# A longer clear behind each gather, and a ring of 35 features

### Which function is being tuned?

```python
fm = emb_table[jnp.arange(N_CAT)[None, :], cat_idx]      # 512 x 26 x 128
h = jax.nn.relu(dense_x @ Wd1 + bd1)
h = jax.nn.relu(h @ Wd2 + bd2)
dense = jax.nn.relu(h @ Wdf + bdf)
Z = jnp.concatenate([fm, dense[:, None, :]], axis=1)     # 27 features
S = jnp.einsum('bie,bje->bij', Z, Z)
x = jnp.concatenate([S[:, iu, ju], dense], axis=-1)      # 351 pairs + 128
x = jax.nn.relu(x @ Wt1 + bt1)                           # 1024
x = jax.nn.relu(x @ Wt2 + bt2)                           # 1024
x = jax.nn.relu(x @ Wt3 + bt3)                           # 512
x = jax.nn.relu(x @ Wt4 + bt4)                           # 256
return jax.nn.sigmoid(x @ Wo + bo)
```

### Which lines change?

Each clear writes 384 words per partition instead of 128, and the ring holds 35 features instead of 38. The scratch tile grows by 1,024 bytes per partition; three slots of 512 bytes go.

```diff
-RING = 38
+RING = 35
 
-PAUSE = 128
+PAUSE = 384
```

### What did one profiled run look like?

One profiled execution on the slowest core, in us unless ns is written; L12 is line 12 of the kernel. 1 busy time (PEld: TensorE's weight loads), 2 busy tenths in 40 slices (PEclk: granted clock), 3 DMA queues, 4 the chain that ended last, 5 costly groups with the idle time before them and its releaser, 6 DMA issues.

```text
span 209.5 us, 3964 instructions
## 1 busy us (share of the span) xinstructions
PE 166.8 (80%) x1744; PEld 125.0 (60%) x1744; DVE 63.9 (31%) x90; ACT 49.6 (24%) x82; POOL 128.5 (61%) x215
## 2 busy tenths in 40 slices
PE   3999991226359999895999998799998979999730
PEld 1244430114249888674898875689886659887420
DVE  2044407050054441411443232155222252221210
ACT  2355785130052302110321201132211111110110
POOL 3889889898889888888888888888300000000000
PEclk9999999555555999998799999999999999999995
DMA  3988897699533233234434433333200000000000
GB/s 102 327 224 278 193 239 209 153 311 300 141 49 44 45 46 52 50 53 52 52 50 50 56 44 50 56 49 50 38 0 0 3 3 3 0 0 0 0 0 0
DMA packets 8891, 17.67 MB, mean 84 GB/s; under 512 B 3249, under 2 KB 4529, under 8 KB 8746
## 3 DMA queue, kind: packets, MB, share of 16 engines
q0 software_dynamic: 3328, 6.82, 22.9%
q1 hardware_dynamic: 5546, 10.60, 15.0%
HBM read 17.41 MB, written 0.00 MB: 83 GB/s over the span
## 4 chain that ended last, share of the span: by engine, by line
PE 62%; POOL 16%; issue 7%; DVE 5%; DMA 4%; ACT 3%; DVEq 0%
PE mp L394 22%; POOL rows L280 13%; PE tp L365 12%; PE mp L414 12%; PE gp L342 6%; PE gp L332 4%; PE mp L430 3%; DMA rows<-in_emb,row_of 3%; PE tp L374 3%; POOL pause L285 3%; DVE xb L614 2%; PE tp L354 1%; ACT a2h L511 1%; DVE raw L642 1%; DMA idx<-in_cat_idx 1%
## 5 line engine op out<-in xcount | busy, mean ns | idle before, releaser
L280 POOL DMA_INDIRECT rows<-in_emb,row_of x104 | 104.9, 1008 | 19.6 <-issue 16.2
L332 PE MATMUL gp<-ident,rows 128*128 128x128 f32 x104 | 18.1, 300 | 13.0 <-DMA rows<-in_emb,row_of 13.0
L365 PE MATMUL tp<-xt,w 117*128 117x128 f32 x192 | 26.0, 293 | 1.5 <-ACT xt L503 1.2
L394 PE MATMUL mp<-w2h,a1h 128*128 128x512 f32 x64 | 26.1, 408 | 0.0
L365 PEld LDWEIGHTS tp<-xt,w 117*128 117x128 f32 x192 | 24.6, 207 | 2.4 <-ACT xt L503 1.5
L394 PE MATMUL mp<-w2h,a1l 128*128 128x512 f32 x64 | 25.6, 400 | 0.0
L394 PE MATMUL mp<-w2l,a1h 128*128 128x512 f32 x64 | 25.5, 399 | 0.0
L332 PEld LDWEIGHTS gp<-ident,rows 128*128 128x128 f32 x104 | 13.9, 154 | 17.4 <-DMA rows<-in_emb,row_of 14.9
L285 POOL MEMSET pause<- 128x128 f32 x104 | 23.0, 221 | 0.1
L342 PE MATMUL gp<-zt 128*32 128x27 f32 x1024 | 13.6, 205 | 10.0 <-issue 9.4
L342 PEld LDWEIGHTS gp<-zt 128*32 128x32 f32 x1024 | 11.9, 120 | 13.0 <-issue 11.8
(11 more groups left out here) (59 smaller groups left out, 166.0 us busy)
## 6 DMA issues: line engine op xcount, KB each, us to landing
w<-in_wt SPq DMA_DIRECT2D x13, 512.0 KB, 5.4
rows<-in_emb,row_of POOLq DMA_INDIRECT x104, 3.6
w<-in_wt SPq DMA_DIRECT2D x3, 468.0 KB
bc<-in_rows SPq DMA_DIRECT2D x1, 1024.0 KB, 10.4
wd_sb<-in_wd SPq DMA_DIRECT2D x1, 512.0 KB, 3.6
w1d<-in_wt SPq DMA_DIRECT2D x1, 512.0 KB, 5.7
wdf_sb<-in_wdf SPq DMA_DIRECT2D x1, 128.0 KB, 3.8
out<-probs SPq DMA_DIRECT2D x4, 0.5 KB, 6.8
```

Source lines behind the costliest of these rows:

```text
L280: pool.indirect_dma_start(out=rows[:, n % RING, :], out_offset=None, in_=emb.rearrange("c v e -> (c v) e"), in_offset=bass.IndirectOffsetO ...
L332: last = pe.transpose(gp[:, g % 4, n * P:(n + 1) * P], rows[:, (N_CAT * t + f0 + n) % RING, :], ident[:])
L365: last = pe.matmul(tp[:, m // 4, (m % 4) * P:(m % 4 + 1) * P], w1[0:PC, k, m * P:(m + 1) * P], xt[0:PC, k, :], start=(k == 0), stop=(k == ...
L394: last = pe.matmul(mp[:, h, :], a[:, k, :], w[:, k, cols], start=(k == 0 and part == 0), stop=(k == M1 - 1 and part == 2))
```

### How long did it take before?

| what | value |
|---|---|
| median of 3 runs | 212.38 us (207.89 to 213.4) |
| the profiled execution | 211.62 us, span 209.5 us |
| TensorE busy | 166.8 us, 80% of the span |
| GpSimd busy | 128.5 us, 61% of the span |
| GpSimd in the chain that ended last | 16% of the span |
| mean granted TensorE clock | 0.905 |

### Did it help?

Run time went up by 7.5%.

The kernel with the change takes 229.26 us (median of 10 runs, 223.5 to 232.3) against 210.63 us before (median of 10 runs, 207.89 to 213.4). The ratio is 1.0745 with an interval of 1.0677 to 1.0813, that is 15.7 us of 210.63 (14.3 to 17.1). Six of the changed kernel's ten executions form a second cluster at 229 to 232 us and the other four took 223.5 to 225.1 us; the ratio leaves that cluster out and the median does not, so the two do not match. The profiled execution took 224.93 us with a span of 222.9 us, 13.4 us more than the span before.

A forecast was written before the change was run, and what follows sets the result against it. TensorE was taken to bound the span, transposing only what GpSimd's gathers had landed. Later gathers of 22.5 us, less 3 given back, less 6.9 of slack, made about 12.5 us of new waiting: 224 us, range 217 to 231.

The forecast's parts named there:

- The main cause: GpSimd's gathers: GpSimd paces itself at 1.39 us per feature, so longer clears delay the last tile's features for TensorE.
- The price of the clear: GpSimd's clear behind each gather: 256 more words cost 0.19 to 0.25 us, so the last gather starts 19.7 to 25.3 us later.
- what long gathers give back: GpSimd's gathers: if wider spacing ends the long ones, up to 5.9 us comes back; half was counted, 3 us.
- The slack: Last tile: the last feature lands at about 151.3 us and TensorE uses it at 158.27 us, 6.9 us to spare.
- the sum of 12.5 us: New waiting on TensorE: 22.5 us of later gathers less 3 less 6.9, 7 to 18 us at the bounds.
- Which feature sets the end: Last tile: its last features set the later end; the first tile's share, 5 to 6 us, is contained in that.
- the third tile's layers: TensorE's wait is spread over layers 1 to 3 there, since that tile's later groups have nearly the same slack.

### Why was the prediction right, and where its sum was not?

**The main cause** was named: GpSimd paces the gathers, a longer clear sits inside each period, and the features of the last tile land too late for TensorE. The clear went from 221 to 435 ns, the last gather started 20.0 us later, and TensorE waited 15.3 us more for rows (28.3 against 13.0 us). With the ring cut to 35 and the clears left at 128 words the kernel took 210.57 us, the same as before (ratio 1.0013), so the ring is no part of it that the runs can show. With 129 words written in two clears, and a period of 1.48 us instead of 1.335, it was 4.25% slower: the time behind each gather is the cause, not the words. In the chain of the profiled execution GpSimd's share went from 16% to 60%.

**The price of the clear** held: 0.19 to 0.25 us were forecast for 256 more words, from a one-word clear of 99 ns and a 128-word clear of 194 to 221 ns; 0.214 us were measured (221 to 435 ns). The last gather started 20.0 us later, against 19.7 to 25.3 forecast less what long gathers give back. Of the latter 3 us were counted and 1.9 came (104 gathers of 1008 ns against 990).

**The slack was mis-sized.** The prediction took 6.9 us between the last feature's landing and its use, from one execution, of 211.62 us. In a profiled execution of 209.18 us, with the small ring and short clears, that slack was 3.3 us (transposes at 154.35 us, gather at 147.77, a landing of 3.33), and the rows of the last tile's fourth group of features, out of seven, were 2.5 us early instead of 6.5, because TensorE came there 4.0 us earlier. A part of the 4.0 us is a gap in the first tile's pair products that no releaser explains: 4.76 us in the first of the two executions, 1.45 us in the other.

With 2.5 us the times fit: with 384 words the fourth group's last gather is 17.9 us later, less 2.5 is 15.4 (15.7 measured); with 256 words 9.7 less 2.5 is 7.2 (7.6 measured). With the 6.5 us of the first execution they would be 11.4 and 3.2. Long clears behind the last three tiles alone cost 13.2 us (9.8 to 16.6): 67 clears of 0.214 us less 2.5 is 11.8, and by the start of that gather in the trace, 12.4 us later, only 9.9. This is a fit of sums. In the run with 256 words TensorE did not wait at that group but 2.62 us at a group of the third tile, behind a gather that took 6.76 us to land, and last at the last tile's fifth group.

So the sum of 12.5 us was 3 us short of the 15.7 measured. That 224 us still comes close to the 224.93 us of the profiled execution is in part luck: the short sum was added to the 211.62 us of an execution that was itself 2.4 us longer than the one of 209.18 us. The two profiled executions are for that reason only 13.4 us apart in span; against the span with the small ring alone, 207.1 us, the changed kernel's 222.9 us are 15.8 us more.

**Which feature sets the end.** The prediction reckoned with the last feature and spread the wait over the third tile's layers. The chain leaves GpSimd earlier, at the gather at 152.27 us, the last of the last tile's fourth group, and TensorE waits 2.79 us for it at 155.60 us, 11.4 us later than before. But the last feature is tight as well: its gather starts at 167.76 us, and TensorE's weight load for it, at 171.20 us, had waited 0.33 us for the rows. By that feature the delay is 20.0 us less a slack of 3.3 us, 16.7 us, and the last transposes are 16.9 us later than with the small ring alone (171.21 against 154.35). So reckoning with the last feature was sound here. The wait was not only in the third tile's layers: TensorE waited in front of transposes in the layers of the first, second and third tiles, eight times and 10.6 us in all, and that wait of 2.79 us was the longest of them.

**TensorE's clock fell, and the sum has no term for it.** Behind the wait of 2.79 us the granted clock was 0.50 from 155.6 to 158.0 us and 0.85 for the next 2 us, where it was 1.00 in the same stretch before. The windows of the kernel after, and below them that of before (us, length, PE, PEld, DVE, ACT, GpSimd busy, granted clock, DMA share, GB/s):

```profile
150.00:155.60 5.60, 2.81 (x26) 2.62 (x25) 1.46 (x2) 1.22 (x2) 4.94 (x9) 0.96 0.30 44
155.60:158.00 2.40, 2.40 (x11) 2.40 (x12) 1.05 (x1) 0.00 (x0) 2.23 (x4) 0.50 0.42 46
158.00:160.00 2.00, 2.00 (x8) 1.58 (x8) 1.27 (x2) 0.82 (x2) 1.69 (x3) 0.85 0.13 33
```

```profile
144.20:146.60 2.40, 2.40 (x18) 2.19 (x17) 1.84 (x3) 0.15 (x1) 2.07 (x5) 1.00 0.39 46
```

From the fourth group's transposes to the last group's TensorE took 15.61 us (155.60 to 171.21) against 14.08 us before (144.19 to 158.27), 1.5 us more for the same instructions. Little of that can be in the time of the kernel: without it TensorE would have reached the last group 1.5 us earlier, and the rows of the last gather were not there yet (167.76 plus the median landing of 3.4 us is about 171.2 us, an estimate). A share of 0.50 is the lower of the clock's two levels, 1.2 GHz. The Trainium skill's page "TensorE: Matmul & The Clock Gate", section "Part 1: The HAM clock gate", lists these two levels, the lower one for an idle or cold engine. The trace agrees: TensorE was busy for 2.81 of the 5.60 us before its clock stood at 0.50.

**What stays open.** Whether the small slack exists at all, or each extra clear is paid as it comes, is not settled by the times. The long clears behind the first tile alone cost 2.3 us (-0.9 to 5.4) and those behind the others 13.2 us, together 15.5 of 15.7, and half the extra words cost half the time (7.6 us). With a slack of only 2.5 us both views give nearly the same numbers. No run shows why TensorE reached the last tile at different times in executions with the same clears.

### What carries over to other kernels?

An engine that only issues loads, and holds 16% of the chain, can come to pace the kernel when its period grows by 0.2 us (here to 60%). What a slower issue costs is the number of issues times the extra time, less the slack; work it out for each group of data that is waited for, and take the largest, since several can be nearly equally tight. A slack is the distance between two engines and one execution gives one sample of it: look for gaps that nothing explains ahead of the place where it is read, and don't count on them as slack.

### What did the runs show of the hardware?

- A GpSimd clear of float32 words over 128 partitions took 98 to 99 ns for 1 word, 221 for 128, 329 for 256 and 435 for 384: 106 to 108 ns for each 128 words from 128 on (0.83 to 0.84 ns per word).
- TensorE sat in the first tile's pair products for 4.76, 1.45, 1.75 and 0.94 us in four executions (before, small ring alone, long clears behind the first tile alone, and after) with no releaser in the profile, and for 4.34, 1.22 and 0.87 us in three more (long clears behind the other tiles, 256 words, two clears); the instructions there are the same in all seven.
- A gathered feature (128 rows of 512 bytes, 65,536 bytes) took 2.4 us at least, 3.4 in the middle and 7.1 at most from issue to landing in the kernel after. The Trainium skill's page "DMA: Bandwidth & Descriptors", section "Anatomy of one DMA — SWDGE (gpsimd) path", fits a fixed 2.0 us and bytes over 436 GB/s, by which an estimate for 65,536 bytes is 2.15 us. That is close to the fastest gather here, and the middle one is 1.25 us longer, so for the deadline of a group the measured 3.4 us counts; a late one can decide, as the 6.76 us that ended a wait of 2.62 us in the run with 256 words. The line of the kernel after for its gathers (L280), us:

```profile
DMA to landing us min/median/max: 2.4/3.4/7.1
```
